# Block-diagonal queries placed by DMA instead of by a GpSimd product

## Chip, cores and metric

One core of a Trainium2 chip. The metric is the device time of one execution in microseconds, as the median of a few runs. One execution more was taken with the hardware profiler; its spans and waits are what the rows below show.

## What is computed

One transformer layer over x of shape (4, 256, 128) in float32: cross-attention with 16 heads of 8 channels, then a mixture of 8 experts of which the best two count.

```python
q = heads(layernorm(x) @ Wq.T + bq)
k, v = heads(ctx @ Wk.T + bk), heads(ctx @ Wv.T + bv)
Srel = skew(q @ Er.T)                       # relative position term, per head
attn = softmax(where(causal, (q @ k.T + Srel) / sqrt(8), -inf))
x = x + attn @ v
g = top2(softmax(layernorm(x) @ gate))      # normalised to sum 1
x = x + sum_e g[e] * (relu(layernorm(x) @ W1[e] + b1[e]) @ W2[e] + b2[e])
```

## The kernel before

The attention of a batch b (256 rows) is cut into eight blocks k of 32 rows. A block has four groups of eight rows. For one group, one product in the array gives the scores of eight heads times eight rows, that is 64 output partitions, so a block takes two halves (heads 0 to 7 and 8 to 15) for each of four groups: 8 calls in `scores` (L616), each of which the profile shows as two matmuls. Only keys up to the block are computed, 32(k+1) of them.

The moving operand `windows` holds for each half 64 partitions of keys (spread there from `kT` by DMA, L428) and 64 partitions of shifted `Er`. The stationary operand `q_mix` matches it. Its index is [partition, b % 2, tile s, half, group, head, row], 64 contiguous values for one matmul. Of its partitions,

- 64 hold the block diagonal: partition (head, channel) holds the head's query only in that head's own columns and zero in the others. It meets the keys. `heads` on GpSimd (L490) makes it as a product of the transposed queries `qT` with a constant 0/1 mask, `head_mask`, in two instructions of 64x1024 for each tile of 128 rows. For the first tile of batch 0 the vector engine does it (`heads0`, L972).
- 64 hold the queries spread over rows (`q_expand`, made by `expand` on GpSimd at L487, turned by TensorE at L577, copied by ScalarE at L811 and L814). They meet `Er`.

Every engine runs a list of steps written out by hand. While block k of batch b is scored, step k of the preparation of batch b + 1 is done: KV, LN_T, Q, Q_T, ROWS_0 to ROWS_3. So `qT` of batch b + 1 is written at L957 by the vector engine in block 3 of batch b, five blocks before its first use. GpSimd's list for a batch is `power`, `expand(2b)`, `heads(b, 0)`, `expand(2b + 1)`, `heads(b, 1)`. `power(j)` (L503) gives the reciprocal deviation which the second layer norm of batch j (`norm2`, L1030) needs.

SyncE (SP) issues nearly all DMAs in one program order: after block n it issues the two `windows` DMAs for the block eight further on, and between these the loads of w1 (n = 1), w2 (n = 3), b1, gate and b2 (n = 5), and the stores.

TensorE works strictly in order too. At the first block of each tile it waits for `heads_ready`. The experts of batches 0 and 1 run after blocks 14 and 22, those of batches 2 and 3 at the end.

Of the kernel before, what the change touches and what calls it, by code (L numbers as in the profile page):

```python
# [28 lines left out]
ALU = mybir.AluOpType  # L29
# [5 lines left out]
P = 128  # L35
# [122 lines left out]


KV, LN_T, Q, Q_T, ROWS_0, ROWS_1, ROWS_2, ROWS_3 = range(8)  # L160

VALUES_T, LN2_T, GATE = range(3)
VW = 32
# [22 lines left out]
def copied_count(b, step):  # L186

    return done_count(b, step) - 4 * b
# [8 lines left out]
def build(nc, t):  # L197
    ctx = ExitStack()
    with ctx:
        def sb(name, shape, dt=F32):  # L200
            return ctx.enter_context(nc.sbuf_tensor(name, shape, dt))
# [4 lines left out]
        def sem(name):  # L206
            return ctx.enter_context(nc.semaphore(name))
# [33 lines left out]
        kT = sb("kT", [D, B, S])  # L241
        v_one = sb("v_one", [P, TILES, H, VW])
        q_sb = sb("q_sb", [P, 2, D])
        qT = sb("qT", [D, 2, P])
        q_expand = sb("q_expand", [P, 2, HALF, 2, ROWS * DH])

        q_mix = sb("q_mix", [P, 2, 2, 2, P // ROWS, HALF, ROWS])
        neg_max = sb("neg_max", [P, 4, GROUPS])
        probs = sb("probs", [P, 3, GROUPS * S])
        probsT = sb("probsT", [P, 3, H, P])  # L250
# [71 lines left out]
        def heads_operands(b, s, half, g0, g1):  # L322

            rows = slice(HP * half, HP * (half + 1))
            shape = [HP, g1 - g0, HALF, ROWS]
            q = qT[rows, s, ROWS * g0:ROWS * g1].rearrange("p (g r) -> p g r", r=ROWS)
            mask = head_mask[rows, HALF * half:HALF * (half + 1)]
            return (q_mix[rows, b % 2, s, half, g0:g1, :, :], q.unsqueeze(2).to_broadcast(shape),
                    mask.unsqueeze(1).unsqueeze(3).to_broadcast(shape))

        def rows_operands(b, i, half):

            rows = slice(HP * (1 - half), HP * (2 - half))
            src = prep_bank(b, ROWS_0 + i)[rows, :].rearrange("p (h g r) -> p g h r", h=4, r=ROWS)
            h0 = 4 * (i % 2)
            return q_mix[rows, b % 2, i // 2, half, :, h0:h0 + 4, :], src

        def spread_operands(b, k, half):

# [40 lines left out]
        heads0_ready = sem("heads0_ready")  # L380
        first_half_ready = sem("first_half_ready")
        heads_ready = sem("heads_ready")

        first_scored = sem("first_scored")
        first_max_ready = sem("first_max_ready")
# [27 lines left out]
        @block.sync  # L413
        def _(sp):
            x_in = t["x"].rearrange("b (s p) d -> p (b s) d", p=P)
            out = t["out"].rearrange("b (s p) d -> p (b s) d", p=P)
            sp.dma_start(x_sb[:, 0:2, :], x_in[:, 0:2, :]).then_inc(x_loaded, 16)
            sp.dma_start(wqkv[:, :], t["wqkv"]).then_inc(wqkv_loaded, 16)

            def er_load(k0, k1):  # L420

                c0, c1 = window(k0, 0), window(k1, 0)
                sp.dma_start(windows[HP:P, 0, c0:c1], t["er"][:, c0:c1]).then_inc(er_loaded[k0], 16)
                sp.dma_start(windows[0:HP, 1, c0:c1], t["er"][:, c0:c1]).then_inc(er_loaded[k0], 16)

            def spread_keys(b, k):
                for half in range(2):
                    sp.dma_start(*spread_operands(b, k, half)).then_inc(spread[k], 16)  # L428

            def store(b):  # L430
                sp.wait_ge(added, E * (b + 1))
                sp.dma_start(out[:, 2 * b:2 * b + 2, :], x1[:, 2 * b:2 * b + 2, :]).then_inc(stored, 16)

            for k0, k1 in ER_CHUNKS[:3]:
                er_load(k0, k1)
            sp.dma_start(x_sb[:, 2:TILES, :], x_in[:, 2:TILES, :]).then_inc(rest_loaded, 16)
            sp.wait_ge(k0_copied, 1)
            spread_keys(0, 1)
            spread_keys(0, 2)
            er_load(*ER_CHUNKS[3])  # L440
            spread_keys(0, 3)
            spread_keys(0, 4)
            er_load(*ER_CHUNKS[4])
            for k in range(5, PER_BATCH):
                spread_keys(0, k)
            for n in range(BLOCKS - PER_BATCH):
                b, k = ORDER[n + PER_BATCH]
                sp.wait_ge(scores_done, n + 1)
                if n % PER_BATCH == 0:
                    sp.wait_ge(prep_copied, copied_count(b, KV))  # L450
                spread_keys(b, k)
                if n == 1:
                    sp.dma_start(w1[:, :, :], t["w1"].rearrange("e d h -> d e h")).then_inc(ffn_loaded, 16)
                if n == 3:
                    sp.dma_start(w2[:, :, :], t["w2"].rearrange("e (c p) d -> p (e c) d", p=P)
                                 ).then_inc(ffn_loaded, 16)
                if n == 5:
                    sp.dma_start(b1_col[:, :], t["b1T"]).then_inc(ffn_loaded, 16)
                    sp.dma_start(gate_sb[:, :], t["gate"]).then_inc(ffn_loaded, 16)
                    sp.dma_start(b2_all[:, :, :].rearrange("p e d -> p (e d)"), t["b2"].partition_broadcast(P)  # L460
                                 ).then_inc(ffn_loaded, 16)
                if n - 1 in FFN_AFTER:
                    store(FFN_AFTER.index(n - 1))
            for b in range(sum(at + 1 < BLOCKS - PER_BATCH for at in FFN_AFTER), B):
                store(b)
            sp.wait_ge(stored, 16 * B)

        @block.gpsimd
        def _(pool):
# [17 lines left out]
                    last = pool.tensor_tensor(*expand_operands(s, half), ALU.mult)  # L487
                last.then_inc(expanded, 1)

            def heads(b, s):  # L490

                pool.wait_ge(prep_copied, copied_count(b, Q_T))
                tiles = 2 * b + s
                pool.tensor_tensor(*heads_operands(b, s, 0, 0, P // ROWS), ALU.mult).then_inc(first_half_ready, 1)  # L494

                pool.wait_ge(first_half_ready, tiles)
                pool.tensor_tensor(*heads_operands(b, s, 1, 0, P // ROWS), ALU.mult).then_inc(heads_ready, 1)  # L497
                pool.wait_ge(heads_ready, tiles)

            def power(j):  # L500
                pool.wait_ge(var2_ready, j + 1)
# [4 lines left out]
            pool.wait_ge(const_loaded, 16)  # L506
            pool.wait_ge(heads0_ready, 1)
            expand(1)
            heads(0, 1)
            for i, (u0, u1) in enumerate(((2, 4), (4, TILES))):  # L510
                pool.wait_ge(var_ready, i + 2)
                pool.tensor_tensor(rstd[:, u0:u1], var_eps[:, u0:u1], minus_half[:, u0:u1], ALU.pow
# [1 line left out]
            for b in range(1, B):  # L514
                if b >= 2:
                    power(b - 2)
                expand(2 * b)
                heads(b, 0)
                expand(2 * b + 1)
                heads(b, 1)  # L520
            power(B - 2)
            power(B - 1)

# [1 line left out]
        def _(pe):  # L525
# [54 lines left out]
            def scores(n):  # L580
                b, k = ORDER[n]
                s = k // PER_TILE
                if n == FIRST_BLOCK[2 * b + s]:
                    pe.wait_ge(rows_copied, 4 * b + 2 * s + 2)
                    if b:
                        pe.wait_ge(prep_copied, copied_count(b, KV))
                    else:
                        pe.wait_ge(k0_copied, 1)
                    if n == 0:
                        pe.wait_ge(half2_copied, 1)  # L590
                        pe.wait_ge(heads0_ready, 1)
                    else:
                        pe.wait_ge(heads_ready, 2 * b + s)
                if n == 0:
                    pe.wait_ge(mask_ready, 1)
                    pe.wait_ge(first_spread, 1)
# [15 lines left out]
                for g in range(GROUPS):  # L612
                    row0 = BLOCK * k + ROWS * g
                    group = (row0 - P * s) // ROWS
                    for half in range(2):
                        pe.matmul(sc[n % 2][HP * half:HP * (half + 1), g, 0:keys],  # L616
                                  q_mix[:, b % 2, s, half, group, :, :].rearrange("p h r -> p (h r)"),
                                  windows[:, half, window(k, g):window(k, g) + keys],
                                  start=(g % 2 == 0), stop=False, tile_position=(0, HP * half),
                                  skip_group_check=True)  # L620
                    if g % 2 == 0:
                        continue
                    for half in range(2):
                        masks = mask_bf[:, HP + BLOCK * (g - 1):HP + BLOCK * (g + 1)]
                        mm = pe.matmul(sc[n % 2][HP * half:HP * (half + 1), g - 1:g + 1, keys - BLOCK:keys],  # L625
                                       mask_bf[:, 0:HP], masks.rearrange("p (g c) -> p g c", g=2),
                                       start=False, stop=True, tile_position=(0, HP * half), skip_group_check=True)
                    if IN_PARTS[n] and g == 1:
                        mm.then_inc(first_scored, 1)
# [295 lines left out]
        def _(dve):  # L925
# [8 lines left out]
            def prep_out(b, step):  # L934
# [17 lines left out]
                                                        op0=ALU.mult, op1=ALU.add)  # L952
                    last.then_inc(prep_copied, 1)
                elif step == Q_T:
                    if b:
                        dve.wait_ge(heads_ready, 2 * b - 1)
                    dve.tensor_copy(qT[:, :, :].rearrange("p s n -> p (s n)"), src[:, 0:S]  # L957
                                    ).then_inc(prep_copied, 1)

            def expand0():  # L960
# [240 lines left out]
```

## Time and profile before

| what | value |
|---|---|
| median of 3 runs | 187.36 us |
| lowest and highest | 186.23, 188.11 us |
| profiled execution | 186.08 us |
| its span in the trace | 184.1 us |
| TensorE busy | 164.6 us (89%) |
| VectorE busy | 135.9 us (74%) |
| ScalarE busy | 104.4 us (57%) |
| GpSimd busy | 52.1 us (28%) |

The span is what the trace covers; the profiled execution's own time is 1.98 us more, for start and end. "Busy" counts time in which an engine has an instruction in work. It doesn't say that this work sets the end: for that the chain of waits is read, and the order of time on each queue.

### The profile page before, as it was taken

To read this page: it belongs to the slowest core of one execution; us is meant where nothing else is said; L and a number is where in the kernel's file an instruction comes from. 1 tells how busy PE (TensorE), PEld (TensorE's weight loads), DVE (VectorE), ACT (ScalarE), POOL (GpSimd) and SP (SyncE) were. 2 spreads that over 40 slices of the span, in tenths; PEclk is the share of its full clock that TensorE was granted. 3 is DMA by queue.
4 is the path that set the end of the run, shared out by engine and by line. 5 is a ranking of instruction groups with operands and counts; after the bars stand their busy time and mean duration, and the time that the engine had idled before them with its cause. 6 is when DMAs were issued, how large, how long until landed. Compare 5 with 4: busy or idle time off the path is not lost.

```text
span 184.1 us, 4684 instructions
## 1 busy us (share of the span) xinstructions
PE 164.6 (89%) x1777; PEld 136.3 (74%) x1778; DVE 135.9 (74%) x403; ACT 104.4 (57%) x271; POOL 52.1 (28%) x44
## 2 busy tenths in 40 slices
PE   6767869999949999999958999997979999999993
PEld 3446648788728899877746899976858788999892
DVE  2599985474998986773996587675598774888973
ACT  2557457794239885356335786429456493554440
POOL 8169199800199600000099800000010000100000
PEclk9999999999999999999996999999999999999999
DMA  5979999999985400024350330006000000001000
GB/s 155 265 180 221 213 193 218 278 261 238 216 170 123 111 0 4 0 51 104 78 130 4 96 95 0 0 4 142 4 2 4 0 0 4 0 4 30 0 2 28
DMA packets 22566, 16.68 MB, mean 91 GB/s; under 512 B 7304, under 2 KB 21520, under 8 KB 22416
## 3 DMA queue, kind: packets, MB, share of 16 engines
q1 hardware_dynamic: 21952, 15.62, 38.8%
q10 hardware_dynamic: 592, 0.77, 1.3%
q8 instruction: 14, 0.23, 0.6%
q14 instruction: 8, 0.07, 0.1%
HBM read 6.49 MB, written 0.52 MB: 38 GB/s over the span
## 4 chain that ended last, share of the span: by engine, by line
PE 62%; DVE 24%; ACT 6%; issue 4%; DMA 2%; ACTq 1%; DVEq 0%
PE sc L716 16%; PE sc L703 14%; PE sc L616 12%; PE pt L646 7%; PE tile_ps L668 6%; DVE probsT L1006 5%; DVE xn L1030 3%; ACT probs L846 3%; DMA ctxT<-in_ctxT 2%; DVE neg_max L992 2%; PE prep_ps L577 2%; DVE q_mix L976 2%; DVE neg_max L985 1%; DVE q_sb L950 1%; DVE q_mix L970 1%
## 5 line engine op out<-in xcount | busy, mean ns | idle before, releaser
L846 ACT ACTIVATE probs<-sc,neg_max 128x32 f32<-128x32 f32 (+7 forms) x128 | 40.2, 378 | 35.8 <-DVE neg_max L985 19.9
L616 PE MATMUL sc<-windows,q_mix 128*64 128x128 f32 (+7 forms) x512 | 42.3, 305 | 1.2 <-ACT q_mix L811 0.6
L870 ACT ACTIVATE hT<-sc,b_col 128x256 f32<-128x256 f32 x64 | 26.7, 471 | 22.6 <-PE sc L703 22.6
L716 PEld LDWEIGHTS sc<-w,hT 128*128 128x128 f32 x256 | 32.7, 191 | 2.6 <-ACT hT L870 0.7
L716 PE MATMUL sc<-w,hT 128*128 128x128 f32 x256 | 34.3, 277 | 0.2
L616 PEld LDWEIGHTS sc<-windows,q_mix 128*64 128x64 f32 x512 | 27.2, 139 | 9.7 <-issue 4.3
L703 PE MATMUL sc<-xn2T,w 128*128 128x256 f32 x128 | 32.4, 380 | 0.0
L503 POOL TENSOR_TENSOR rstd<-var_eps,minus_half 128x2 f32<-128x2 f32 x4 | 2.8, 705 | 97.0 <-DVE var_eps L1022 97.0
L1006 DVE COPY probsT<-pt 128x512 f32<-128x512 f32 (+3 forms) x45 | 22.3, 495 | 9.6 <-PE pt L646 9.2
L1092 DVE SCALAR_TENSOR_TENSOR x<-sc,gates,x 128x128 f32<-128x128 f32 x64 | 19.5, 346 | 12.5 <-PE sc L716 12.0
L646 PE MATMUL pt<-wide,probs 128*128 128x128 f32 (+3 forms) x172 | 25.6, 282 | 2.3 <-ACT probs L846 2.2
L646 PEld LDWEIGHTS pt<-wide,probs 128*128 128x128 f32 (+3 forms) x172 | 18.0, 131 | 7.8 <-ACT probs L846 3.6
L703 PEld LDWEIGHTS sc<-xn2T,w 128*128 128x128 f32 x128 | 22.1, 191 | 1.8
L1086 DVE SCALAR_TENSOR_TENSOR x<-b_all,gates,x 128x128 f32<-128x128 f32 x64 | 19.6, 348 | 0.9
L992 DVE TENSOR_REDUCE neg_max<-sc 128x4 f32<-128x128 f32 (+7 forms) x32 | 16.0, 501 | 3.2 <-PE sc L625 2.9
L487 POOL TENSOR_TENSOR q_expand<-q_sb,wide 128x512 f32<-128x512 f32 x14 | 15.4, 1124 | 5.6 <-DVE q_mix L976 4.9
L985 DVE TENSOR_REDUCE neg_max<-sc 128x2 f32<-128x256 f32 (+4 forms) x20 | 11.0, 552 | 6.0 <-PE sc L625 5.8
L494 POOL TENSOR_TENSOR q_mix<-qT,wide 64x1024 f32<-64x1024 f32 x7 | 14.3, 2048 | 0.0
L828 ACT ACTIVATE probsT<-pt 128x512 f32<-128x512 f32 (+3 forms) x19 | 10.9, 595 | 5.7 <-PE pt L646 5.7
L497 POOL TENSOR_TENSOR q_mix<-qT,wide 64x1024 f32<-64x1024 f32 x7 | 13.6, 1950 | 0.5
L668 PE MATMUL tile_ps<-probsT,v_one 128*32 128x128 f32 x384 | 12.1, 275 | 1.0 <-issue 1.0
L625 PE MATMUL sc<-mask_bf 128*64 128x64 bf16 x128 | 12.9, 194 | 0.0
(104 smaller groups left out, 173.4 us busy)
## 6 DMA issues: line engine op xcount, KB each, us to landing
windows<-kT SPq DMA_DIRECT2D x8, 256.0 KB, 5.6
windows<-kT SPq DMA_DIRECT2D x8, 224.0 KB, 4.8
windows<-kT SPq DMA_DIRECT2D x8, 192.0 KB, 4.1
windows<-in_er SPq DMA_DIRECT2D x2, 672.0 KB, 9.7
windows<-kT SPq DMA_DIRECT2D x8, 160.0 KB, 3.7
windows<-kT SPq DMA_DIRECT2D x8, 128.0 KB, 3.6
w<-in_w SPq DMA_DIRECT2D x1, 1024.0 KB, 10.6
windows<-kT SPq DMA_DIRECT2D x8, 96.0 KB, 3.0
```

The lines of the kernel that those rows point to most:

```text
L487: last = pool.tensor_tensor(*expand_operands(s, half), ALU.mult)
L616: pe.matmul(sc[n % 2][HP * half:HP * (half + 1), g, 0:keys], q_mix[:, b % 2, s, half, group, :, :].rearrange("p h r -> p (h r)"), windows[ ...
L646: mm = pe.transpose(pt[unit % 2][0:m * keys, i * P:(i + 1) * P], probs[:, n % 3, m * i * pitch(n) + key0:m * i * pitch(n) + key0 + m * key ...
L668: mm = pe.matmul(tile_ps[VW * q:VW * (q + 1), P * m:P * (m + 1)], v_one[:, 2 * b + c, 4 * m + q, :], probsT[:, s + c, 4 * m + q, :], start ...
L703: mm = pe.matmul(h_ps(b, i % 2)[:, c, :], w1[:, e, P * c:P * (c + 1)], tok, start=True, stop=True)
L716: mm = pe.matmul(o_ps(b, i % 2)[:, s, :], hT[:, i % HT_BUFS, c, s * P:(s + 1) * P], w2[:, 2 * e + c, :], start=(c == 0), stop=(c == 1))
L846: last = act.activation(probs[:, n % 3, g * pitch(n):g * pitch(n) + keys], sc[n % 2][:, g, 0:keys], ACT.Exp, bias=neg_max[:, n % 4, g:g + 1])
L870: last = act.activation(hT[:, i % HT_BUFS, c, :], h_ps(b, i % 2)[:, c, :], ACT.Relu, bias=b1_col[:, 2 * e + c:2 * e + c + 1])
L992: dve.tensor_reduce(neg_max[:, n % 4, g0:], sc[n % 2][:, g0:, 0:keys], AX.X, ALU.max, negate=True).then_inc(max_ready, 1)
L1006: last = dve.tensor_copy(out, src)
L1086: last = dve.scalar_tensor_tensor(out=x1[:, u, :], in0=b2_all[:, e, :], scalar=gates[:, u, e:e + 1], in1=x1[:, u, :], op0=ALU.mult, op1=AL ...
L1092: last = dve.scalar_tensor_tensor(out=x1[:, u, :], in0=o_ps(b, i % 2)[:, s, :], scalar=gates[:, u, e:e + 1], in1=x1[:, u, :], op0=ALU.mult ...
```

## The change

From batch 1 on the block diagonal is no longer computed. SyncE copies each head's eight partitions of `qT` by a DMA of its own straight into that head's place in `q_mix`, 16 DMAs for a batch (`diagonal`), placed after the `windows` DMAs of block 3 of the batch before, and ahead of the load of w2 in batch 0. The zeros around the diagonal are written once: for slot 1 by two GpSimd memsets, for slot 0 they are left over from batch 0's products. GpSimd keeps `heads` for tile 1 of batch 0 only.

So that a DMA writes long runs, the order of `q_mix` within a half becomes [head, row, group], with groups innermost, and `qT` becomes [tile, row, group]. The 64 values of one matmul's stationary operand then lie 16 elements (64 bytes) apart. The copies that write the other 64 partitions read PSUM with a step of 8 elements and write contiguously, and so does the copy that makes `qT`.

```diff
+DIAGONAL_AT = Q_T
-        qT = sb("qT", [D, 2, P])
+        qT = sb("qT", [D, 2, ROWS, P // ROWS])
-        q_mix = sb("q_mix", [P, 2, 2, 2, P // ROWS, HALF, ROWS])
+        q_mix = sb("q_mix", [P, 2, 2, 2, HALF, ROWS, P // ROWS])
...
-            src = prep_bank(b, ROWS_0 + i)[rows, :].rearrange("p (h g r) -> p g h r", h=4, r=ROWS)
+            src = prep_bank(b, ROWS_0 + i)[rows, :].rearrange("p (h g r) -> p h r g", h=4, r=ROWS)
...
+            def diagonal(b):
+
+                sp.wait_ge(prep_copied, copied_count(b, Q_T))
+                if b == 1:
+                    sp.wait_ge(diagonal_zeroed, 2)
+                for h in range(H):
+                    rows = slice(DH * h, DH * (h + 1))
+                    sp.dma_start(q_mix[rows, b % 2, :, h // HALF, h % HALF, :, :], qT[rows, :, :, :]
+                                 ).then_inc(diagonal_loaded, 16)
...
                 spread_keys(b, k)
+                if k == DIAGONAL_AT:
+                    diagonal(b)
                 if n == 1:
                     sp.dma_start(w1[:, :, :], t["w1"].rearrange("e d h -> d e h")).then_inc(ffn_loaded, 16)
                 if n == 3:
...
             expand(1)
-            heads(0, 1)
+            heads1()
+            for half in range(2):
+                rows = slice(HP * half, HP * (half + 1))
+                pool.memset(q_mix[rows, 1, :, half, :, :, :], 0.0).then_inc(diagonal_zeroed, 1)
+                pool.wait_ge(diagonal_zeroed, half + 1)
...
                 expand(2 * b)
-                heads(b, 0)
                 expand(2 * b + 1)
-                heads(b, 1)
...
+                    elif b == 0:
+                        pe.wait_ge(heads_ready, 1)
                     else:
-                        pe.wait_ge(heads_ready, 2 * b + s)
+                        pe.wait_ge(diagonal_loaded, 16 * H * b)
...
-                                  q_mix[:, b % 2, s, half, group, :, :].rearrange("p h r -> p (h r)"),
+                                  q_mix[:, b % 2, s, half, :, :, group].rearrange("p h r -> p (h r)"),
...
-                    if b:
-                        dve.wait_ge(heads_ready, 2 * b - 1)
-                    dve.tensor_copy(qT[:, :, :].rearrange("p s n -> p (s n)"), src[:, 0:S]
+                    if b == 1:
+                        dve.wait_ge(heads_ready, 1)
+                    elif b:
+                        dve.wait_ge(diagonal_loaded, 16 * H * (b - 1))
+                    dve.tensor_copy(qT[:, :, :, :], src[:, 0:S].rearrange("p (s g r) -> p s r g", s=2, r=ROWS)
```

## Rows read from the trace of the kernel before

**Rows 1.** The page: busy us, share of the span, instructions of two engines.

```profile
PE 164.6 (89%) x1777; PEld 136.3 (74%) x1778; DVE 135.9 (74%) x403; ACT 104.4 (57%) x271; POOL 52.1 (28%) x44
```

**Rows 2.** The page: the chain that ended last, shares of the span by engine.

```profile
PE 62%; DVE 24%; ACT 6%; issue 4%; DMA 2%; ACTq 1%; DVEq 0%
```

**Rows 3.** The chain in order of time: start us, length us, what.

```profile
40.03 0.60 ACT q_mix L814
...
58.38 0.35 PE tile_ps L688 x4
...
82.38 0.60 ACT q_mix L814
```

**Rows 4.** Timeline of the SP queue: start us, us, line, operation (consecutive ones merged).

```profile
26.77 0.92 SPq L453 DMA_DIRECT2D w<-in_w  x1
27.74 5.57 SPq L428 DMA_DIRECT2D windows<-kT  x4
...
32.68 0.63 SPq L428 DMA_DIRECT2D windows<-kT  x1
33.77 1.15 SPq L455 DMA_DIRECT2D w<-in_w  x1
...
42.13 0.45 SPq L460 DMA_DIRECT2D b_all<-in_b  x1
```

**Rows 5.** Line L428, the windows DMAs: issue in ns, then issue to landing.

```profile
L428 SPq DMA_DIRECT2D windows<-kT x62: 590/620/3652, 7.4 to 124.7; - x62
...
DMA to landing us min/median/max: 2.1/4.0/12.2
```

**Rows 6.** Timeline of PE: first blocks of batches 1, 2, 3, and one idle.

```profile
38.71 0.43 PE L616 MATMUL sc<-windows,q_mix 128*64 128x32 f32 x8
...
40.88 0.67 PE L536 MATMUL prep_ps<-ctxT,wqkv 128*128 128x256 f32 x2 [0.33 <-ACT q_mix L814]
...
81.10 0.42 PE L616 MATMUL sc<-windows,q_mix 128*64 128x32 f32 x8
...
124.96 0.43 PE L616 MATMUL sc<-windows,q_mix 128*64 128x32 f32 x8
```

**Rows 7.** Timeline of DVE: preparation of batch 1, two second layer norms.

```profile
23.49 0.61 DVE L950 SCALAR_TENSOR_TENSOR q_sb<-prep_ps,rstd,bq_scaled 128x128 f32<-128x128 f32 x2
...
25.28 0.41 DVE L957 COPY qT<-prep_ps 128x256 f32<-128x256 f32 x1
...
51.84 2.98 DVE L1030 TENSOR_SCALAR xn<-x,mean_var,rstd 128x128 f32<-128x128 f32 x2
...
94.19 2.98 DVE L1030 TENSOR_SCALAR xn<-x,mean_var,rstd 128x128 f32<-128x128 f32 x2
```

**Rows 8.** Timeline of POOL: a memset, a power, and the start of batch 2's work.

```profile
1.71 2.61 POOL L474 MEMSET v_one<- 128x2944 f32 x1
...
18.40 0.70 POOL L512 TENSOR_TENSOR rstd<-var_eps,minus_half 128x2 f32<-128x2 f32 x1 [0.17 <-DVE var_eps L1105]
...
50.75 2.09 POOL L487 TENSOR_TENSOR q_expand<-q_sb,wide 128x512 f32<-128x512 f32 x2
52.80 1.94 POOL L494 TENSOR_TENSOR q_mix<-qT,wide 64x1024 f32<-64x1024 f32 x1
```

**Rows 9.** Three stretches: us, busy by engine, granted clock, DMA share, GB/s.

```profile
93.00:97.30 4.30, 1.57 (x14) 0.92 (x11) 4.30 (x6) 1.47 (x6) 4.22 (x5) 0.98 0.48 117
97.30:100.70 3.40, 3.38 (x22) 2.24 (x22) 1.76 (x4) 2.42 (x6) 3.32 (x3) 0.53 0.02 5
50.90:55.00 4.10, 1.35 (x12) 0.90 (x10) 4.10 (x6) 1.22 (x5) 4.02 (x4) 1.00 0.80 169
```

**Rows 10.** Groups by line and form: busy us, mean ns; last, ns of one line.

```profile
L716 PEld LDWEIGHTS sc<-w,hT 128*128 128x128 f32 x256 | 32.7, 191 | 2.6 <-ACT hT L870 0.7 <-issue 0.7
...
L616 PEld LDWEIGHTS sc<-windows,q_mix 128*64 128x64 f32 x512 | 27.2, 139 | 9.7 <-issue 4.3 <-ACT q_mix L811 1.1
...
L811 ACT ACTIVATE q_mix<-prep_ps x12: 592/592/593, 27.4 to 125.6; 64x512 f32<-64x512 f32 x12
```

More of the change, by code:

```diff
@@ L324, in heads_operands @@
             rows = slice(HP * half, HP * (half + 1))
-            shape = [HP, g1 - g0, HALF, ROWS]
-            q = qT[rows, s, ROWS * g0:ROWS * g1].rearrange("p (g r) -> p g r", r=ROWS)
+            shape = [HP, HALF, ROWS, g1 - g0]
             mask = head_mask[rows, HALF * half:HALF * (half + 1)]
-            return (q_mix[rows, b % 2, s, half, g0:g1, :, :], q.unsqueeze(2).to_broadcast(shape),
-                    mask.unsqueeze(1).unsqueeze(3).to_broadcast(shape))
+            return (q_mix[rows, b % 2, s, half, :, :, g0:g1],
+                    qT[rows, s, :, g0:g1].unsqueeze(1).to_broadcast(shape),
+                    mask.unsqueeze(2).unsqueeze(3).to_broadcast(shape))
         def rows_operands(b, i, half):
             rows = slice(HP * (1 - half), HP * (2 - half))
-            src = prep_bank(b, ROWS_0 + i)[rows, :].rearrange("p (h g r) -> p g h r", h=4, r=ROWS)
+            src = prep_bank(b, ROWS_0 + i)[rows, :].rearrange("p (h g r) -> p h r g", h=4, r=ROWS)
             h0 = 4 * (i % 2)
-            return q_mix[rows, b % 2, i // 2, half, :, h0:h0 + 4, :], src
+            return q_mix[rows, b % 2, i // 2, half, h0:h0 + 4, :, :], src
         def spread_operands(b, k, half):
@@ L382, in build @@
         heads_ready = sem("heads_ready")
+        diagonal_zeroed = sem("diagonal_zeroed")
+        diagonal_loaded = sem("diagonal_loaded")
         first_scored = sem("first_scored")
@@ L488, in expand, with heads1 @@
                 last.then_inc(expanded, 1)
[L490 to L498, printed above, removed]
+            def heads1():
+                pool.wait_ge(prep_copied, copied_count(0, Q_T))
+                pool.tensor_tensor(*heads_operands(0, 1, 0, 0, P // ROWS), ALU.mult).then_inc(first_half_ready, 1)
+                pool.wait_ge(first_half_ready, 1)
+                pool.tensor_tensor(*heads_operands(0, 1, 1, 0, P // ROWS), ALU.mult).then_inc(heads_ready, 1)
+                pool.wait_ge(heads_ready, 1)
             def power(j):
```

## Prediction

> **What bounds the kernel now.** I read the page's busy shares first. GpSimd, which the change relieves, is busy for 28% of the span and TensorE for 89% [rows 1]. The chain that ended last holds TensorE for 62%, the vector engine for 24%, ScalarE for 6% and GpSimd for nothing [rows 2]. So the GpSimd products that go, 12 x 1.94 = 23 us [rows 8], are worth little by themselves. What they are worth must come through an engine that waits for GpSimd, and what the new DMAs cost must come through an engine that waits for them. I looked for both in order of time.
>
> The vector engine does wait on GpSimd, in a way that no semaphore shows. The second layer norm's two subtractions take 2.98 us at 51.84 and again at 94.19 [rows 7], for 2 x 128x128 values, while GpSimd works without a gap beside them: expansion 50.75 to 52.84, then a head product 52.80 to 54.74 [rows 8]. TensorE has little to do meanwhile: 1.35 us of work in 4.1 us, and 1.57 in 4.3 us [rows 9]. This is on the path.
>
> The new DMAs' user is the first block of each batch, at 38.71, 81.10 and 124.96 [rows 6]. TensorE runs in order, so if the diagonal isn't there it holds back all that is queued behind it: turning of block 7, keys and values of batch 2, block 9, and with them ScalarE's exponentials and the vector engine's copies.
>
> **Part 1, the queue of SyncE, batch 1.** This is the largest term. The change puts 16 DMA issues behind the windows DMAs of block 3. Their inputs are ready early: qT of batch 1 is written at 25.28 to 25.69 [rows 7]. But SyncE is late. It gets through w1 at 26.77 and the four windows DMAs after it at 27.74 to 33.31 [rows 4], so `diagonal(1)` can't begin before 33.35. One issue costs 590 to 620 ns [rows 5], with the gap 0.64 us from one to the next. The nearest other price is 0.45 us, for b2 [rows 4]. Nothing in the trace is issued for less. No DMA of 8 partitions is among these, but the issue doesn't follow the bytes (the windows DMAs grow with the keys by a factor of 8 in the code, and shortest and median are 590 and 620 ns), so I take 0.64.
> - The sixteenth issue starts at 33.35 + 15 x 0.64 = 42.95. With 2.1 to 4.0 us to landing [rows 5], nearer the low end since the queue has drained by then, I take 2.55: all are there at 45.5.
> - TensorE would need them at 38.71 [rows 6]. Stall 6.8 us. During it ScalarE ends its row copies, for which TensorE idles 0.33 us at 40.88 now [rows 6], so 6.4 us are left.
> - Bounds: at 0.45 us an issue and 2.1 us to landing, 33.35 + 6.75 + 2.1 = 42.2, stall 3.5, net 3.2 us. At 0.64 and 4.0 us, net 7.9 us. If each small issue had to wait on a full queue as the slowest did (3.65 us [rows 5]), more; I take w1 as the reason for the waits here, since the four issues behind it took 5.57 us together and the last of them 0.63 again [rows 4].
>
> **What is queued behind these issues on SyncE.** w2 moves from 33.77 to about 43.6, b2 from 42.13 to about 52 and the windows DMAs of blocks 4 to 7 by some 10 us. TensorE itself moves by 6.4. The user of the expert loads is the gate product at 58.38 [rows 3], then at 64.8; b2 issued at 52 has 12 us. I count nothing. If that cover failed it would add directly, a few microseconds.
>
> **Batches 2 and 3.** The diagonal of batch 2 can start when qT is written, some 57.5 with the shift, and takes 10.2 + 2.6 us: about 71, needed at 81 + 6. That of batch 3: about 107 + 5, needed at 125 + 5. Hidden, with 15 us to spare, at any price of the range. The wait of `qT` for the previous batch's DMAs is over long before too.
>
> **Part 2, the clock.** TensorE was nearly idle in 93.0 to 97.3 (1.57 us busy) and its granted clock was then 0.53 for 3.4 us, close to the lower of the two levels; after the similar stretch to 55.0 the clock stayed at 1.00 [rows 9]. The new stall is longer and entirely empty, so I expect a fall: 3.4 x (1 - 0.53) = 1.6 us. Bounds 0 and twice that.
>
> **Part 3, GpSimd's products go.** At 51.84 the first subtraction waits for the second half of the expansion and the second one for the head product of 1.94 us [rows 7, 8]. After the change the next instruction on GpSimd is the expansion of the other tile, 2.09 / 2 = 1.05 us. Saved: 1.94 - 1.05 = 0.9 us, at each of two batches: -1.8 us. Bounds: 0 (the same order of alternation can't help) and -6.0 (nothing left of either 2.98).
>
> **Part 4, the memsets.** Two of 64 x 2048 values. A memset of 2944 values per partition took 2.61 us [rows 8], so 1.8 us each, 3.6 together, starting at 18.3 and pushing the power at 18.40 to 22.0 to 22.7. Its user is the query step at 23.49 [rows 7]. Hidden by 0.8 us. A delay of 1 or 2 us here would fall into the stall of part 1 in any case, since SyncE doesn't wait for it. Nothing.
>
> **Part 5, reading in steps of 64 bytes.** No row shows a stationary operand read in steps. A load of 64 contiguous columns took 139 ns and of 128 columns 191 ns [rows 10], so 0.81 ns a column and 52 ns for the 64. Lower bound: no cost. If each column took twice that, 16 loads a block, two halves side by side, would add 8 x 52 = 0.42 us where loads set the pace. That is so only where the matmul behind is short, in blocks of 32, 64 and in part 96 keys: 1.0 us a batch; batch 0's share falls into the stall, so 3.0 us. The ScalarE row copies of 64x512 (592 ns [rows 10]) read PSUM in steps of 32 bytes: at half rate about 0.36 us more each. Two of them end on the chain at 82.38 (and two at 40.03, which the stall now covers) [rows 3], and two more for batch 3: 1.4 us. Together +4.4. Four times the column time would put nearly all blocks under the loads: 13 to 17 us. I take the lower bound, nearest to the rows (the same number of columns, the same engine). The Trainium skill's page "Advanced Engine Details and Errata", section "Memory Cachelines", speaks against this change: at least two hits on a 16-byte line are needed for full rate. By that rule the case of doubled loads holds and the sum is 4.4 us higher; no row of before tests it.
>
> **Sum** against the profiled execution: 186.08 + 6.4 + 1.6 - 1.8 = 192.3 us. The median of the runs before lies 1.28 above that execution, within their own scatter of 1.9; I add 0.9 for that: **193.2 us**.
>
> **The rivals**, on the scale of the median.
> - *Strided reads cost too*, on top of the stall: 193.2 + 4.4 = 197.6, and beyond 202 at four times. For it: nothing in the code hides the step. Against: loads of the blocks with many keys are covered. 27%, and 5% for beyond 202.
> - *Cheap issue*: 0.45 us each, net 3.2 us of stall and a clock that doesn't fall: 187.36 + 3.2 - 1.8 = 188.8. 11%.
> - *Faster*: the block diagonal is there in time. Its place is SyncE's queue between 33.3 and 38.7: it needs (38.71 - 2.1 - 33.35) / 16 = 0.20 us an issue or less. Then only the relief of the vector engine is left, -1.8, and the fall of the clock at 97.3 may go too (TensorE's idle time before it is 0.9 shorter), -1.6: 184 to 185.6. Against it stands the lowest price in the trace, 0.45. 5%.
> - *It doesn't do what it says*: the vector engine is blocked by the expansions as long as by the products and part 3 gives nothing: +1.8, 195.0. That lies within my forecast's own range and isn't counted apart.
>
> **Chances and range.** The forecast (190 to 195.8) 52%, strided 27%, cheap issue 11%, faster 5%, very slow 5%. The range from 188.3 to 200 leaves out the last two and parts of the others. A measurement of this kernel tells about 1% from no change, 185.5 to 189.2: faster 0.05, the same 0.09 (most of the cheap issue case), slower 0.86.
>
> **What the new profile would show.** Sixteen issues of 0.6 us on SyncE from 33.4 on and w2 behind them at 43 to 44; a PE idle of 6 to 7 us ahead of the first block of batch 1, released by the DMA into q_mix, and no such idle ahead of batches 2 and 3; a granted clock near 0.5 after it; subtractions of about 2.1 us for two at the two layer norms; load durations at L616 still 139 ns and row copies still 592 ns. Loads well above 139 ns or row copies of 0.9 us would mean the strided rival. No idle at 38.7 would make the prediction wrong altogether, and so would a wait for expert weights at the first gate product.

## The result, and the profile after

| | before | after |
|---|---|---|
| median of runs | 187.38 us (4 runs) | 193.69 us (4 runs) |
| lowest, highest | 186.23, 188.11 | 193.24, 194.24 |
| ratio | | 1.034, 95% interval 1.028 to 1.041 |
| profiled execution, its span | 186.08, 184.1 us | 193.96, 192.2 us |
| GpSimd busy | 52.1 us | 32.3 us |

The change makes the kernel slower by 3.4%. In the experiments below a median is of all executions, while a ratio leaves out those more than 1.5% above the fastest of their kernel; four profiles are of such an execution (the layout alone, batches 2 and 3 only, half the heads, two blocks earlier), with the start some 2 us late and the clock dipping in the first 30 us, so mainly durations and orders are read from them.

**The stall.** The timeline of TensorE in the changed kernel, around batch 1's first block (start us, length us, line, operation; in brackets the idle time before):

```profile
37.80 0.60 PE L696 MATMUL tile_ps<-wide,pv_sb 128*128 128x128 f32 x4
46.03 0.67 PE L634 MATMUL sc<-windows,q_mix 128*64 128x32 f32 x8 [7.63 <-issue]
...
90.61 0.67 PE L634 MATMUL sc<-windows,q_mix 128*64 128x32 f32 x8
...
132.83 0.64 PE L634 MATMUL sc<-windows,q_mix 128*64 128x32 f32 x8
```

Against [rows 6] the first block of batch 1 starts 7.3 us later, those of batches 2 and 3 9.5 and 7.9 us later, without an idle ahead of them. For the idle ahead of batch 1 the profile says "issue", that is, it shows no releaser; the queue of SyncE fills this in:

```profile
26.10 0.92 SPq L468 DMA_DIRECT2D w<-in_w  x1
27.07 5.68 SPq L431 DMA_DIRECT2D windows<-kT  x4
32.84 11.82 SPq L440 DMA_DIRECT2D q_mix<-qT  x16
45.21 0.80 SPq L470 DMA_DIRECT2D w<-in_w  x1
...
52.06 0.43 SPq L475 DMA_DIRECT2D b_all<-in_b  x1
...
62.18 12.16 SPq L440 DMA_DIRECT2D q_mix<-qT  x16
...
103.88 11.99 SPq L440 DMA_DIRECT2D q_mix<-qT  x16
```

The sixteen issues take 11.82 us, 0.74 us from one to the next. The last starts near 44.0 and TensorE goes on at 46.03, 2.1 us later. w2 and b2, behind them, are issued 11.4 and 9.9 us later than in [rows 4]. The gate product at 67.50 doesn't wait for them:

```profile
67.50 0.51 PE L706 MATMUL tile_ps<-gate_sb,xn2T 128*128 128x8 f32 x4
```

In batches 2 and 3 the last issue ends at 74.3 and 115.9, 16 us ahead of the use.

**The loads of TensorE.** By line and form (busy us, mean ns), and one line's copies (shortest, median, longest ns):

```profile
L634 PEld LDWEIGHTS sc<-windows,q_mix 128*64 128x64 f32 x512 | 38.7, 203 | 15.1 <-issue 11.6 <-ACT q_mix L829 1.1
L734 PEld LDWEIGHTS sc<-w,hT 128*128 128x128 f32 x256 | 32.8, 192 | 2.6 <-issue 0.7 <-ACT hT L888 0.7
```

```profile
L829 ACT ACTIVATE q_mix<-prep_ps x12: 592/592/593, 26.9 to 133.5; 64x512 f32<-64x512 f32 x12
...
L977 DVE COPY qT<-prep_ps x3: 407/409/410, 24.8 to 103.4; 128x256 f32<-128x256 f32 x3
```

The vector engine's copy in the kernel before:

```profile
L957 DVE COPY qT<-prep_ps x3: 410/410/410, 25.3 to 93.5; 128x256 f32<-128x256 f32 x3
```

Of [rows 10] only the first kind changed: a load of 64 columns with a step of 64 bytes takes 203 ns instead of 139, 1 ns more a column. The load of 128 contiguous columns is the same. The copies that now read PSUM with a step of 32 bytes cost the same: 592 ns on ScalarE, 409 against 410 on the vector engine.

**The vector engine is less blocked.** Its timeline, for the rows of [rows 7], with GpSimd beside the subtractions:

```profile
24.77 0.41 DVE L977 COPY qT<-prep_ps 128x256 f32<-128x256 f32 x1
...
59.34 4.14 POOL L502 TENSOR_TENSOR q_expand<-q_sb,wide 128x512 f32<-128x512 f32 x4
...
60.49 2.04 DVE L1050 TENSOR_SCALAR xn<-x,mean_var,rstd 128x128 f32<-128x128 f32 x2
...
68.53 0.17 DVE L1069 TENSOR_SCALAR neg_top<-sorted 128x2 f32<-128x2 f32 x1
```

The two subtractions take 2.04 us, 0.94 less than before. GpSimd now has only expansions of about 1.05 us each beside them. The small operation at L1069 took 1.63 us before, at the matching place, also beside a head product (58.90 to 60.85):

```profile
59.24 1.63 DVE L1049 TENSOR_SCALAR neg_top<-sorted 128x2 f32<-128x2 f32 x1
```

The chain that ended last ran on TensorE there, so nothing on it waited for this one.

**The clock.** Two stretches of the change, then two of the same kernel in another execution (the run `after_again` below) (us, busy by engine, granted clock, DMA share, GB/s):

```profile
46.00:49.00 3.00, 2.97 (x29) 2.94 (x30) 0.96 (x2) 0.47 (x2) 0.00 (x0) 0.50 0.73 205
62.70:66.50 3.80, 3.80 (x25) 2.63 (x26) 2.15 (x5) 2.59 (x6) 0.78 (x1) 0.55 0.24 57
```

```profile
46.00:51.00 5.00, 4.87 (x38) 4.54 (x40) 1.10 (x3) 1.42 (x5) 0.00 (x0) 0.54 0.80 230
60.00:66.00 6.00, 4.48 (x46) 3.43 (x43) 5.62 (x10) 3.76 (x11) 4.13 (x5) 1.00 0.59 116
```

After the stall the clock is at the lower of its two levels in both, for 3 us or more. The fall of [rows 9] is gone; in one execution there is one a batch earlier instead, in the other none.

### The profile page after: what moved, and what is told of

Read it like the earlier page. It is cut to its first block, busy times and chain, and to the rows that moved or that the text cites. A ratio compares the mean times of both kernels' runs of the same rounds, so it can differ in the third digit from the quotient of the medians.

```text
span 192.2 us, 4717 instructions
## 1 busy us (share of the span) xinstructions
PE 171.9 (89%) x1777; PEld 147.6 (77%) x1778; DVE 132.9 (69%) x403; ACT 104.3 (54%) x271; POOL 32.3 (17%) x34
## 4 chain that ended last, share of the span: by engine, by line
PE 64%; DVE 21%; issue 6%; ACT 5%; DMA 2%; ACTq 0%; DVEq 0%
PE sc L734 15%; PE sc L634 14%; PE sc L721 14%; PE pt L664 9%; PE tile_ps L686 6%; DVE probsT L1026 5%; ACT probs L864 2%; DMA ctxT<-in_ctxT 2%; DVE xn L1050 2%; PE prep_ps L593 2%; DVE q_mix L996 2%; DVE neg_max L1012 1%; DVE neg_max L1005 1%; DVE q_sb L968 1%; DVE q_mix L990 1%
## 5 line engine op out<-in xcount | busy, mean ns | idle before, releaser
L634 PE MATMUL sc<-windows,q_mix 128*64 128x128 f32 (+7 forms) x512 | 49.7, 334 | 8.5 <-issue 7.9
L634 PEld LDWEIGHTS sc<-windows,q_mix 128*64 128x64 f32 x512 | 38.7, 203 | 15.1 <-issue 11.6
L664 PE MATMUL pt<-wide,probs 128*128 128x128 f32 (+3 forms) x172 | 26.7, 290 | 1.2 <-ACT probs L864 1.1
L664 PEld LDWEIGHTS pt<-wide,probs 128*128 128x128 f32 (+3 forms) x172 | 18.9, 136 | 6.4 <-issue 2.7
L686 PEld LDWEIGHTS tile_ps<-probsT,v_one 128*32 128x32 f32 x384 | 10.0, 110 | 1.5 <-issue 1.3
L593 PE MATMUL prep_ps<-wide,q_expand 128*128 128x128 f32 x48 | 7.4, 276 | 1.5 <-POOL q_expand L502 1.5
```

The source lines that it names most:

```text
L634: pe.matmul(sc[n % 2][HP * half:HP * (half + 1), g, 0:keys], q_mix[:, b % 2, s, half, :, :, group].rearrange("p h r -> p (h r)"), windows[ ...
L664: mm = pe.transpose(pt[unit % 2][0:m * keys, i * P:(i + 1) * P], probs[:, n % 3, m * i * pitch(n) + key0:m * i * pitch(n) + key0 + m * key ...
L686: mm = pe.matmul(tile_ps[VW * q:VW * (q + 1), P * m:P * (m + 1)], v_one[:, 2 * b + c, 4 * m + q, :], probsT[:, s + c, 4 * m + q, :], start ...
```

## The experiments

All ratios are to the kernel before, measured beside it on the same chip.

### The layout alone

```diff
-        q_mix = sb("q_mix", [P, 2, 2, 2, P // ROWS, HALF, ROWS])
+        q_mix = sb("q_mix", [P, 2, 2, 2, HALF, ROWS, P // ROWS])
```

with `qT` and the copies to match; no DMA into the diagonal, all products as before.

> The kernel before with nothing but the new order of values inside q_mix and qT: every product stays on GpSimd or the vector engine, no diagonal DMA. Theory: the stride of 64 bytes makes each stationary load about 64 ns longer (203 instead of 139 ns), and the score blocks grow by 0.2 us per four groups of loads in the short blocks and 0.05 in the long ones; by the timelines of before and after that is 1.7 us a batch, nearly all on TensorE's path: 190 to 193 us. Rival: the loads are longer but covered by other matmuls, and nearly the whole of the change's 6.3 us is the stall ahead of batch 1: under 188.5 us.

Measured: ratio 1.008 (1.003 to 1.014), median 189.6 us. Its loads take 203 ns, as in the change. So the loads cost something, but 1.5 us by the ratio and not 3 to 6: neither end as written. The medians lie 2.5 us apart (189.6 against 187.1), so the size is uncertain by about a microsecond. The blocks of few keys do grow in length:

```profile
41.50 0.67 PE L616 MATMUL sc<-windows,q_mix 128*64 128x32 f32 x8
42.03 0.65 PE L616 MATMUL sc<-windows,q_mix 128*64 128x32 f32 x8
```

0.67 us for eight matmuls, where [rows 6] have 0.42 and 0.43. The whole costs less than the sum of such delays, so a part of them doesn't reach the end. The chain of waits passes through the vector engine and ScalarE in the short blocks too, which may be what covers it; that is argued, and how large a part in which block wasn't measured. GpSimd's products and the row copies aren't slower in the new layout (1.89 against 1.95 us, and 592 ns as before).

### Steps of 8 and 16 bytes

Kernel before, groups interleaved by 2 or by 4:

```diff
-        q_mix = sb("q_mix", [P, 2, 2, 2, P // ROWS, HALF, ROWS])
+        q_mix = sb("q_mix", [P, 2, 2, 2, P // ROWS // 2, HALF, ROWS, 2])
```

> The kernel before with pairs of groups interleaved in q_mix: the 64 stationary values lie 8 bytes apart. Products and row copies are cut into two instructions each for this, so the total time says little; the load's duration is what is looked at. By a cost that begins where two values no longer share a line of 16 bytes: 139 ns as before. By a cost of any step: above 170 ns.

> The same with four groups interleaved: the 64 stationary values lie 16 bytes apart (products and row copies in four instructions each). By a cost that begins at one value a line of 16 bytes: 203 ns, as at 64 bytes. By a cost that grows with the distance: between 139 and 203 ns.

Measured, the loads' shortest, median and longest in ns, at 8 and then at 16 bytes:

```profile
L621 PEld LDWEIGHTS sc<-windows,q_mix x512: 135/138/231, 14.7 to 152.5; 128*64 128x64 f32 x171
```

```profile
L621 PEld LDWEIGHTS sc<-windows,q_mix x512: 192/205/231, 15.6 to 154.6; 128*64 128x64 f32 x171
```

138 ns at 8 bytes, 205 at 16, 203 at 64. The price is there once each value has a line of 16 bytes to itself and doesn't grow with the distance from 16 to 64. The Trainium skill, page "Advanced Engine Details and Errata", section "Memory Cachelines", asks for at least two hits on a 16-byte line. The loads agree with it: 138 ns with two values to a line, 205 with one. (Totals 192.7 and 194.6 us, one execution each, hold the cut-up products and copies and say nothing here.)

### DMAs for batches 2 and 3 only

```diff
-                if k == DIAGONAL_AT:
+                if k == DIAGONAL_AT and b >= 2:
                     diagonal(b)
```

and `heads(1, 0)`, `heads(1, 1)` back on GpSimd, without the memsets.

> The change without its DMAs for batch 1: GpSimd computes batch 1's products as before, DMAs place those of batches 2 and 3. Theory: no idle ahead of batch 1 and no fall of the clock there; what stays is the layout's cost, less the 1.0 us that each of two second layer norms gains: 2 to 3 us below the run with the layout alone, 188 to 190.5 us. Rival: the DMAs of batches 2 and 3 cost something too (a queue behind them, an idle ahead of their first block): not below the run with the layout alone.

Measured: ratio 0.989 (0.981 to 0.997), median 185.2 us, 4.5 points below the change's 1.034 and below the range that was expected. It is some 1% below the kernel before, from few executions (four), although it has the slow loads (202 ns). So what makes the change slow is batch 1. Against the layout alone the DMAs of the other two batches give 2.0% (1.0083 / 0.9888), 3.6 us: more than the 2 x 0.9 us by which the subtractions get shorter (2.11 and 2.04 us). The profile of the layout alone has a fall of the clock at 101 us, and this one has none at its place, 100 us (us, busy by engine, granted clock; first the layout alone, then this one):

```profile
101.00:104.00 3.00, 2.75 (x18) 1.92 (x20) 1.93 (x5) 1.86 (x4) 2.84 (x3) 0.50 0.02 5
```

```profile
100.00:104.00 4.00, 4.00 (x43) 3.71 (x44) 3.03 (x8) 3.62 (x10) 0.42 (x1) 1.00 0.06 14
```

That fits the rest of the gain: 3 us and more at half the clock are worth some 1.5 us. It is read from one profile of each. The granted clocks on record point the same way: the median over the executions is 0.98 for the layout alone and 0.995 here.

### Half the heads of batch 1 by DMA

```diff
-                for h in range(H):
+                for h in range(HALF if b == 1 else H):
```

and GpSimd computes the other half's two products for batch 1.

> The change with only heads 0 to 7 of batch 1 placed by DMA (8 issues instead of 16); heads 8 to 15 of that batch are computed by GpSimd. Theory: the stall is SyncE's issues at 0.74 us each, so it shrinks by 5.9 us, from 7.6 to about 1.7 us, and TensorE's clock doesn't fall for it: 186.5 to 189 us. Rival: the stall is the landing of the last transfer behind a full queue, whatever the number of small DMAs: the idle stays above 5 us and the time above 192 us.

Measured: ratio 0.999 (0.994 to 1.005), median 187.84 us. SyncE's queue, and TensorE around batch 1's first block:

```profile
34.66 5.99 SPq L440 DMA_DIRECT2D q_mix<-qT  x8
```

```profile
41.45 0.60 PE L707 MATMUL tile_ps<-wide,pv_sb 128*128 128x128 f32 x4
42.01 0.65 PE L645 MATMUL sc<-windows,q_mix 128*64 128x32 f32 x8
```

Eight issues take half of the sixteen's time, and no idle is left ahead of the block. TensorE got there some 3.6 us later than in the change (42.0 against 38.4) and the first issue was only 1.8 us later, so the DMAs had more room here than they would otherwise have: the 1.7 us of idle that were expected are neither shown nor excluded. The ratio lies 1.0 point above that of the run before, which has no DMAs for batch 1; 1.7 us of idle would be 0.9. The rival, a stall above 5 us, is out.

### The sixteen issues two blocks earlier

```diff
-                if k == DIAGONAL_AT:
+                if (b, k) in ((1, 1), (2, DIAGONAL_AT), (3, DIAGONAL_AT)):
                     diagonal(b)
```

> The change with batch 1's 16 diagonal DMAs issued two blocks earlier in SyncE's list, after the windows DMAs of block 1 and so ahead of the load of w1 (batches 2 and 3 as in the change). Theory: SyncE reaches this place at 26.1 us, when qT is written already; 16 x 0.74 us on, the last lands near 40 us, the stall is 1.6 instead of 7.6 us and the clock doesn't fall: 185.5 to 188 us. Rival: what is now behind them (w1, the windows DMAs of batch 1's blocks 2 to 7) comes too late and takes the place of the stall: 190 us or more.

Measured: ratio 1.007 (1.002 to 1.012), median 188.94 us. That is between the two expectations, and both theories hold in part. TensorE's timeline:

```profile
43.01 0.65 PE L634 MATMUL sc<-windows,q_mix 128*64 128x32 f32 x8 [0.38 <-issue]
...
56.96 0.82 PE L634 MATMUL sc<-windows,q_mix 128*64 128x160 f32 x8 [2.60 <-DMA windows<-kT]
```

The idle of 7.63 us has become 0.38. At block 4 of batch 1 there is another, of 2.60 us, for windows DMAs that are now behind the diagonal and w1. The 11.8 us of SyncE's time have moved and not gone.

### TensorE kept at work through the stall

```diff
                     else:
+                        if n == 8:
+                            pe.wait_ge(exp_done, n - 1)
+                            keep_clock(KEEP)
                         pe.wait_ge(diagonal_loaded, 16 * H * b)
```

> The change with 32 matmuls of zeros (bf16, 512 columns, into a score bank that is free) put into TensorE's list just ahead of its wait for batch 1's diagonal, so that the engine works through the stall. Theory: the stall stays (the DMAs are no earlier), but the clock doesn't fall after it, which cost about 1.6 us of TensorE's work between 46 and 49 us: 1.2 to 2 us below the change, 191.7 to 192.5 us. Rival: work after the stall is bound by other engines, so the low clock is free: within 0.5 us of the change.

Measured with 32: ratio 1.031 (1.022 to 1.041), median 193.29 us, too wide to decide. The profile showed that the matmuls of zeros ended early, and names the releaser of the stall:

```profile
38.91 7.07 PE L757 MATMUL sc<-zeros 128*128 128x512 bf16 x32
47.44 0.64 PE L638 MATMUL sc<-windows,q_mix 128*64 128x32 f32 x8 [1.47 <-DMA q_mix<-qT]
```

So the run was repeated with 38, beside the change.

> The change with 38 matmuls of zeros ahead of the wait for batch 1's diagonal (32 before, which ended 1.5 us early). Theory: in the first such run the whole stretch from the first block of batch 1 to the end was 2.4 us shorter than in the change (143.8 against 146.2 us), since neither of two falls of the clock came; the median hid it in the scatter of the stall. Then it is 1.5 to 2.4 us below the change run beside it. Rival: this is one profile's luck, and the median stays within 0.7 us of the change.

> The change itself once more, beside the next two on one chip, so that they can be compared closely: 193.7 us, within 1%.

Measured: the change 193.58 us (1.035, 1.030 to 1.040), with 38 matmuls 192.54 us (1.028, 1.023 to 1.032): 1.0 us less, between the two expectations. Its clock is 1.00 in the whole profile. From the first block of batch 1 to the end it needs 190.9 - 47.09 = 143.8 us, the change 191.5 - 46.13 = 145.4 us. But the zeros ran on to 47.16 in this profile and so held the block back by about 1 us themselves:

```profile
38.79 8.37 PE L757 MATMUL sc<-zeros 128*128 128x512 bf16 x38
47.09 0.67 PE L638 MATMUL sc<-windows,q_mix 128*64 128x32 f32 x8
```

So the fall after the stall costs 1.6 us by this pair of profiles, in which it is the only one ahead of the last microseconds. The change's first profile, which has the fall at 63 us as well, needs 146.2 us for the same stretch, 0.8 more. The medians' 1.0 us, or some 2 us without the filler's own delay, are for all falls of the change's usual execution together.

### GpSimd's order in the kernel before

Nothing of the change; old layout, all products kept.

```diff
-                if b >= 2:
-                    power(b - 2)
                 expand(2 * b)
+                if b >= 2:
+                    power(b - 2)
+                    pool.wait_ge(xn2_ready, b - 1)
                 heads(b, 0)
```

> The kernel before, old layout and all products kept, with one thing changed in GpSimd's order for batches 2 and 3: the first expansion goes ahead of the power that the second layer norm needs, and the head products wait until that layer norm's two subtractions are done. Theory: the subtractions take 2.98 us only because GpSimd's instructions block them; alone they take about 0.7 us, so 2.2 us are saved twice, and TensorE's idle stretch before the clock falls shrinks: 181 to 184.5 us. Rival: the subtraction is slow for another reason or the wait moves elsewhere (power or expansion later, TensorE waiting for them): 186.5 to 188 us.

Measured: ratio 0.968 (0.961 to 0.975), median 181.05 us, the fastest of all and at the low end of the expected range. The subtractions over all four batches, shortest, median and longest in ns:

```profile
L1031 DVE TENSOR_SCALAR xn<-x,mean_var,rstd x8: 333/336/343, 52.0 to 155.5; 128x128 f32<-128x128 f32 x8
```

They were up to 1.98 us each. The timeline of GpSimd and the vector engine at batch 2 shows what they now run beside:

```profile
47.94 2.14 POOL L487 TENSOR_TENSOR q_expand<-q_sb,wide 128x512 f32<-128x512 f32 x2 [11.82 <-issue]
...
48.33 0.82 DVE L1018 TENSOR_TENSOR x<-attn,x_sb 128x128 f32<-128x128 f32 x1
...
50.18 0.70 POOL L503 TENSOR_TENSOR rstd<-var_eps,minus_half 128x2 f32<-128x2 f32 x1
...
52.01 0.59 DVE L1031 TENSOR_SCALAR xn<-x,mean_var,rstd 128x128 f32<-128x128 f32 x2
...
52.67 1.95 POOL L494 TENSOR_TENSOR q_mix<-qT,wide 64x1024 f32<-64x1024 f32 x1 [1.79 <-DVE xn L1031]
```

2.4 us are saved at each of the two places; the addition at L1018 is blocked a little instead (0.82 instead of 0.29 us), since the expansion now runs beside it. And TensorE's clock is 1.00 in the whole span, without the fall of [rows 9]. GpSimd is as busy as before (52.3 us). So in the kernel before it isn't the amount of its work that cost this time, but when it was done.

### GpSimd's new order in the change

> The change with GpSimd's new order for batches 2 and 3 (first expansion ahead of the power, the second one only after the layer norm's subtractions). Theory: the subtractions fall from 1.97 to 0.6 us, twice, and the idle stretch of TensorE beside them shrinks, so that the fall of the clock at 63 us goes too: 2.7 to 4.5 us below the change, 189.2 to 191 us; the stall ahead of batch 1 stays. Rival: the relief that the change gave already is all there is, and the rest of the subtractions' time was covered: within 1 us of the change.

Measured: ratio 1.025 (1.021 to 1.030), median 192.26 us, 1.3 us below the change beside it, where at least 2.7 were expected. The subtractions took 334 ns each as they should, and there was no fall at 63 us. But that fall isn't there in every execution of the change either, as the second of its two profiles shows, so it couldn't be counted on; without it 2.7 us were expected. From the first block of batch 1 to the end this profile needs 191.2 - 47.51 = 143.7 us, 1.7 us less than the change run beside it (145.4), with the clock low after the stall for about as long. But it gets to that block 1.4 us later (47.51 against 46.13). Between 24 and 28 us its granted clock was 0.57, where both profiles of the change have 1.00, and SyncE began the diagonal at 34.33 instead of 32.95. So in the profile a gain of 1.7 us is nearly used up by a later start. Whether that holds for the other executions, and what takes the last microsecond in the median, is open.

## Why the prediction was right or wrong

The forecast was 193.2 us in a range of 188.3 to 200, measured 193.69. The sign, the place of the largest term and its mechanism were right. That the number is so close is in part luck: for the profiled execution the sum was 192.3 and 193.96 was measured, since the stall was sized too small and the loads' price left out, and the 0.9 us added for the median made up for half of it.

- **The queue of SyncE, batch 1** (forecast: net 6.4 us). Right in place and kind: shown by the queue's rows, by half the heads and by the earlier place. The idle was 7.6 us instead of 6.8. The block starts 7.3 us later, and as the 0.33 us of idle of [rows 6] are gone, the net is 7.0. The mis-sized term is the price of an issue, 0.74 us from one to the next instead of the windows DMAs' 0.64: 15 x 0.10 = 1.5 us more. The start was 0.5 us earlier (32.84) and the landing 2.1 instead of 2.55 us, which gives back 1.0; TensorE was ready 0.3 us earlier, which adds 0.3.
- **What is behind it on SyncE** (nothing). Right for the change. With the DMAs two blocks earlier the cover ended and a wait of 2.60 us appeared.
- **Batches 2 and 3 hidden.** Right, with 16 us to spare.
- **The clock** (1.6 us, bounds 0 and 3.2). The fall came, 0.50 for 3 us of work, and it is worth 1.6 us by one pair of profiles. The fall at 63 us wasn't foreseen; it is there in one of two profiles.
- **GpSimd's products go** (-1.8 us). The durations fell by 0.94 us at each place, as worked out. What that is worth in the total wasn't measured by itself. The bound of -6.0 us, which I gave as "nothing left of either", turned out to be what could be had by another way: the new order alone takes 3.2% off the kernel before.
- **The memsets** (hidden). Right: 1802 ns each, the power followed at 21.51 and the query step wasn't late.
- **Reading in steps of 64 bytes** (taken at nothing). This step failed. The loads take 203 instead of 139 ns, and the layout alone costs 0.8%, 1.5 us. The rival had the mechanism and the duration of the load about right (52 ns more, 64 measured), but its 4.4 us were some three times too much by that ratio: 1.4 of them stood on row copies that didn't get slower at all, and the rest took every delay of a short block to reach the end. "The same number of columns, the same engine" was no reason to choose the lower bound; the rule of the Trainium skill that I had beside it was the better guide.
- **From profile to median** (+0.9 us). The change's median lies 0.3 us below its profiled execution, so this term wasn't there. The medians moved by 6.3 us, the profiled executions by 7.9. The terms measured one by one, 7.0 + 1.6 - 1.9 + 1.5 = 8.2 us, are near the profiled pair. It is no exact account: the stall takes in what the layout costs in batch 0, and the falls at 97 us (gone) and at 63 us (new) are taken to cancel. In the medians 1.6 us less are seen, 1.3 of them on the side of the kernel before. The granted clocks on record point to the reason. Of its 43 executions beside the experiments the 15 with a mean clock of 0.987 or more took 185.2 to 186.9 us, the 28 with 0.982 or less 186.7 us or more. The profiled execution, at 0.991 and 186.08 us, is one of the first kind, and the median (187.38 us) one of the second.

Not tried: a layout with long runs for the DMA and a step of at most 8 bytes for the loads, and the DMAs of batches 2 and 3 together with the new order.

## What to carry to other kernels

A short operation of the vector engine on the path can be held up by GpSimd without any semaphore. Compare the longest with the shortest of a line, and if they differ by several times, move GpSimd's work or hold it back by a wait before taking it away: here the order gave 3.2%, while taking 38% of the work away from GpSimd, with the DMAs and the layout that this took, lost 3.4%. Small DMAs are paid for on the queue that issues them, one by one; count them times the price, from the moment at which the queue really gets there, and set that against the first use. A layout chosen for the DMA's runs is paid for at every read, so look at the step of the operand that is read most often.

## What the runs showed of the hardware

- A weight load of 64 float32 columns: 139 ns contiguous, 138 ns with a step of 8 bytes, 205 ns with 16, 203 ns with 64.
- ScalarE and VectorE reading PSUM with a step of 32 bytes: no difference (592 and 409 ns against 592 and 410).
- An issue of a DMA of 8 partitions x 2 runs of 512 bytes: 0.69 us (0.74 from one to the next), more than the 0.62 us of a windows DMA of up to 256 KB.
- Two subtractions of 128x128 on the vector engine: 0.59 us alone, 2.04 us beside GpSimd instructions of 1.05 us, 2.98 us beside one of 1.05 and one of 1.95 us.
- Whether the clock falls after a sparse stretch differs from one execution of a kernel to the next (0.55 from 62.7 us in one profile of the change, 1.00 from 60 to 66 us in the other).
